# Two-layer graph GRU on a dense adjacency: the order of the gates and the closing of the last row in the last sweep

## The edit

The gates of a row follow the tile products of the next row throughout. For the last row, the sum that `acc2` already holds is folded into `left_m` during steps 10 and 11; its final products are then read from their bank by VectorE and ScalarE without the addition to `acc2`. The closing sums of the rows at steps 13 and 14 go to GpSimd. The order of the closing operations of the last rows on ScalarE and VectorE is rewritten.

```diff
-    GATES_AFTER = [[]] * 2 + [[k] for k in range(NB - 5)] + [[NB - 5, NB - 4], [NB - 3], [NB - 2]]
...
@@ gpsimd
+            for q in (2 * NB - 3, 2 * NB - 2):
+                k = gate_set(q)
+                pool.wait_ge(z_applied, q + 1)
+                pool.tensor_tensor(mix[k], mix[k], n_gate[k], ALU.add).then_inc(mix_summed, 1)
@@ tensor
                 late_products(row, before + [NB - 1])
-                for g in GATES_AFTER[k]:
-                    gate_products(1, NB + g)
+                if k >= 1:
+                    gate_products(1, NB + k - 1)
             gate_products(1, 2 * NB - 1)
@@ scalar
-            for k, (row, before) in enumerate(LAST):
+            for k, (row, before) in enumerate(LAST[:-1]):
                 cat_state(NB + k, row)
                 act.wait_ge(late_added, group[row, (before + [NB - 1])[0]] + 1)
                 act.wait_ge(cat_m, NB + k)
                 act.activation(m_up[HI, :], acc2[LO, row, :], ACT.Copy).then_inc(up_moved, 1)
-                for g in GATES_AFTER[k]:
-                    sigmoids(1, NB + g)
-                    tanh(1, NB + g)
+                if k >= 1:
+                    sigmoids(1, NB + k - 1)
+                    tanh(1, NB + k - 1)
+
+                if k == 10:
+                    act.activation(left_m[HI, :], acc2[LO, LAST[-1][0], :], ACT.Copy).then_inc(tail_moved, 1)
+
+            row, before = LAST[-1]
+            cat_state(2 * NB - 1, row)
+            act.wait_ge(tile_done, number[2, row, NB - 1])
+            act.wait_ge(cat_m, 2 * NB - 1)
+            act.activation(m_up[HI, :], late[group[row, before[0]] % 2][LO, :], ACT.Copy).then_inc(up_moved, 1)
+            sigmoids(1, 2 * NB - 2)
             sigmoids(1, 2 * NB - 1)
+            tanh(1, 2 * NB - 2)
             tanh(1, 2 * NB - 1)
@@ vector
             def second_layer_out(q, row):
                 k = gate_set(q)
                 res = resid[row // 8][:, row % 8, :]
-                step(dve.tensor_tensor(mix[k], mix[k], n_gate[k], ALU.add))
+                if 2 * NB - 3 <= q <= 2 * NB - 2:
+                    dve.wait_ge(mix_summed, q - 2 * NB + 4)
+                else:
+                    step(dve.tensor_tensor(mix[k], mix[k], n_gate[k], ALU.add))
...
-            for k, (row, before) in enumerate(LAST):
-                q, behind = NB + k, GATES_AFTER[k - 1] if k else []
+            for k, (row, before) in enumerate(LAST[:-1]):
+                q = NB + k
                 add_late(row, before + [NB - 1])
-                for g in behind:
-                    blend(NB + g, LAST[g][0])
+                if k >= 2:
+                    blend(q - 2, LAST[k - 2][0])
                 dve.wait_ge(n_done, cat_freed(q))
                 dve.wait_ge(up_moved, q + 1)
                 dve.tensor_tensor(cat_of(q)[HI, :], acc2[HI, row, :], m_up[HI, :], ALU.add).then_inc(cat_m, 1)
-                if k < NB - 1:
-                    for g in behind:
-                        second_layer_out(NB + g, LAST[g][0])
-                for g in GATES_AFTER[k]:
-                    candidate(1, NB + g)
-            second_layer_out(2 * NB - 3, LAST[NB - 3][0])
-            candidate(1, 2 * NB - 1)
-            for q in (2 * NB - 2, 2 * NB - 1):
-                blend(q, LAST[q - NB][0])
-                second_layer_out(q, LAST[q - NB][0])
+                if k >= 2:
+                    second_layer_out(q - 2, LAST[k - 2][0])
+                if k >= 1:
+                    candidate(1, q - 1)
+                if k == 11:
+                    dve.wait_ge(tail_moved, 1)
+                    step(dve.tensor_tensor(left_m[HI, :], acc2[HI, LAST[-1][0], :], left_m[HI, :], ALU.add))
+            row, before = LAST[-1]
+            q, dst = 2 * NB - 1, cat_of(2 * NB - 1)[HI, :]
+            dve.wait_ge(n_done, cat_freed(q))
+            dve.wait_ge(tile_done, number[2, row, NB - 1])
+            step(dve.tensor_tensor(dst, late[group[row, before[0]] % 2][HI, :], left_m[HI, :], ALU.add))
+            dve.wait_ge(up_moved, q + 1)
+            dve.tensor_tensor(dst, dst, m_up[HI, :], ALU.add).then_inc(cat_m, 1)
+            blend(q - 2, LAST[NB - 3][0])
+            candidate(1, q - 1)
+            second_layer_out(q - 2, LAST[NB - 3][0])
+            candidate(1, q)
+            blend(q - 1, LAST[NB - 2][0])
+            blend(q, row)
+            second_layer_out(q - 1, LAST[NB - 2][0])
+            second_layer_out(q, row)
```

More of the change, by code:

```diff
@@ L268, in adjacency_gru_two_layers @@
         out_ready = sem("out_ready")
+        mix_summed = sem("mix_summed")
+        tail_moved = sem("tail_moved")
         dve_step = sem("dve_step")
```

## What the kernel has to compute

```python
def _ggc(x, adj, W, wih, whh, bih, bhh):
    m = adj @ (x @ W)
    gi = m @ wih.T + bih
    gh = x @ whh.T + bhh
    i_r, i_z, i_n = jnp.split(gi, 3, axis=-1)
    h_r, h_z, h_n = jnp.split(gh, 3, axis=-1)
    r = jax.nn.sigmoid(i_r + h_r)
    z = jax.nn.sigmoid(i_z + h_z)
    n = jnp.tanh(i_n + r * h_n)
    return (1.0 - z) * n + z * x
h = jax.nn.relu(_ggc(x, adj, W1, wih1, whh1, bih1, bhh1))
return jax.nn.relu(_ggc(h, adj, W2, wih2, whh2, bih2, bhh2))
# and around it: h = relu(layernorm(x)); x = x + that result
```

## The kernel as it stood

| what | before |
|---|---|
| median of 3 runs | 939.23 us (938.71 to 939.36) |
| profiled execution, its own time | 939.09 us |
| span of the profile | 937.0 us |
| TensorE (PE) busy | 910.4 us, 97% |
| VectorE (DVE) busy | 610.2 us, 65% |
| ScalarE (ACT) busy | 110.4 us, 12% |
| GpSimd (POOL) busy | 237.6 us, 25% |

### One profiled run, no edit

One profiled execution on the slowest core, in us unless ns is written; L12 is line 12 of the kernel. 1 busy time (PEld: TensorE's weight loads), 2 busy tenths in 40 slices (PEclk: granted clock), 3 DMA queues, 4 the chain that ended last, 5 costly groups with the idle time before them and its releaser, 6 DMA issues.

```text
span 937.0 us, 14384 instructions
## 1 busy us (share of the span) xinstructions
PE 910.4 (97%) x5876; PEld 418.2 (45%) x5876; DVE 610.2 (65%) x939; ACT 110.4 (12%) x238; POOL 237.6 (25%) x311
## 2 busy tenths in 40 slices
PE   5899999999999999999999999999999999999996
PEld 1223334344443535454454645546455464653332
DVE  5411414265374848485876958779687897986887
ACT  3220100000101010101001010010100101002553
POOL 1200102032141413141432414324142252441000
PEclk9999999999999999999999999999999999999999
DMA  9999999999999999999999999999999999899992
GB/s 358 420 422 421 421 422 420 421 421 421 420 421 421 407 421 407 422 385 422 378 407 418 370 422 380 409 407 372 422 373 412 409 390 392 333 415 420 402 386 69
DMA packets 53634, 371.62 MB, mean 397 GB/s; under 512 B 5952, under 2 KB 8128, under 8 KB 8896
## 3 DMA queue, kind: packets, MB, share of 16 engines
q1 hardware_dynamic: 53568, 370.70, 97.3%
HBM read 368.58 MB, written 2.10 MB: 396 GB/s over the span
## 4 chain that ended last, share of the span: by engine, by line
PE 89%; DMA 8%; DVE 1%; issue 1%; SPq 0%; ACT 0%; DVEq 0%
PE low L410 35%; PE late L382 25%; PE up L382 20%; DMA ring<-adj_tiles 8%; PE late L433 5%; PE hr_ps L459 1%; PE hr_ps L456 1%; PE iz_ps L456 1%; PE up L456 1%; PE hr_ps L477 1%; PE up L459 0%; SPq L284 0%; SPq L280 0%; DVE sums L710 0%; DVE sums L721 0%
## 5 line engine op out<-in xcount | busy, mean ns | idle before, releaser
L382 PE MATMUL up<-ring,y 128*64 128x512 f32 x728 | 170.1, 603 | 15.5 <-DVE y L738 8.1
L382 PE MATMUL late<-ring,y 128*64 128x512 f32 x728 | 167.9, 596 | 0.8 <-DVE acc L644 0.8
L644 DVE TENSOR_TENSOR acc<-late,acc 128x512 f32<-128x512 f32 x136 | 93.5, 688 | 106.5 <-PE late L382 56.1
L410 PE MATMUL low<-ring,terms 128*64 128x256 f32 x864 | 157.5, 379 | 0.0
L346 POOL TENSOR_TENSOR terms<-y 128x256 f32<-128x256 f32 x108 | 92.5, 857 | 191.1 <-PE low L410 189.9
L655 DVE TENSOR_TENSOR sums<-ring 128x512 f32<-128x512 f32 x108 | 112.9, 1045 | 35.9 <-PE low L410 22.2
L410 PE MATMUL low<-ring,y 128*64 128x256 f32 x864 | 111.6, 379 | 0.0
L410 PE MATMUL low<-sums,y 128*64 128x256 f32 x864 | 111.6, 379 | 0.0
L410 PEld LDWEIGHTS low<-ring,terms 128*64 128x64 f32 x864 | 90.2, 137 | 46.7
L410 PE MATMUL low<-sums,terms 128*64 128x256 f32 x432 | 110.9, 379 | 0.0
L382 PEld LDWEIGHTS up<-ring,y 128*64 128x64 f32 x728 | 49.6, 137 | 109.7 <-issue 90.5
(11 more groups left out here) (107 smaller groups left out, 643.8 us busy)
## 6 DMA issues: line engine op xcount, KB each, us to landing
ring<-adj_tiles SPq DMA_DIRECT2D x302, 1024.0 KB, 11.8
hold<-adj_tiles SPq DMA_DIRECT2D x45, 1024.0 KB, 12.5
hold<-x_feat SPq DMA_DIRECT2D x2, 1024.0 KB, 11.1
out_feat<-hold SPq DMA_DIRECT2D x16, 128.0 KB, 5.1
hs<-x_tok SPq DMA_DIRECT2D x3, 384.0 KB, 14.4
cst<-consts SPq DMA_DIRECT2D x1, 518.0 KB, 7.0
hs<-x_tok SPq DMA_DIRECT2D x1, 512.0 KB, 11.9
hs<-x_tok SPq DMA_DIRECT2D x1, 256.0 KB, 6.0
```

Source lines behind the costliest of these rows:

```text
L382: last = pe.matmul(acc[half, :], st[:, c, cols], tile[:, c, :], start=first and c < 2, stop=True, skip_group_check=True)
L410: return pe.matmul(low[bank][half, part], st, moving, start=first, stop=True, skip_group_check=True)
L644: dve.tensor_tensor(acc2[:, row, :], late[g % 2][:, :], acc2[:, row, :], ALU.add).then_inc(late_added, 1)
```

## Expected

The prediction took TensorE to bound the kernel, so only the tail could move: 1.5 us saved on the path to the last gate products and 0.1 in the closing part, 1.6 off 939.23, or 937.6 us, range 936.8 to 938.8.

## Timing with the edit

Change in run time: -0.21%.

The changed kernel takes 937.0 us, the median of 15 runs, beside 939.28 for the kernel before in the same comparison: the ratio is 0.9979, with a 95% interval of 0.9971 to 0.9987. Of 939.28 us that is 2.0 us less, 1.2 to 2.7 by the interval; the two medians themselves lie 2.3 us apart.

A forecast was written before the change was run, and what follows sets the result against it.

The forecast's parts named there:

- TensorE's work up to the last products stays: Up to the last row's tile products: TensorE's products unchanged, so these should again end at 924.75 us.
- The path to the last gate products, 1.5 us saved: From the last tile products' end to the last gate products' start: 1.9 us instead of 3.4, 1.5 saved.
- The mechanism: Last row: VectorE and ScalarE arrive as in the steady stretch; the copy reads the bank directly while VectorE adds beside it.
- the term for ScalarE's lateness: After the last row's products: ScalarE's state copy ends some 0.2 us later, as in the steady stretch.
- The closing part stays almost whole, 0.1 us saved: From the last gate products' start to the last VectorE instruction's end: 6.7 us stays almost whole, 0.1 saved.
- the one trade that the forecast named: Closing part: VectorE sheds one sum of about 0.42 us, but then waits for GpSimd's sum of about 0.86.
- The step that failed: Closing part: counted 0.1 us saved, from one sum shed by VectorE and its wait for GpSimd's sum.
- The rival: gates that arrive before their messages: After three one-tile rows inside the sweep: TensorE stalls 1.2 us each, 3.6 in all, time 941.2; slower given 0.06.

## Afterwards

### Why the prediction was right, and where its parts were off

The main cause: the gates now follow evenly one row behind, which frees VectorE and ScalarE in time for the last row, and only then does the direct read of the bank shorten the path to the last gate products. That path, from the end of the last tile products to the start of the last gate products, fell from 3.37 to 1.75 us. In the kernel before, two rows' gates were caught up at step 13, and VectorE began on the last products 0.62 us late, ScalarE's copy 1.71 us; after the change they began 0.12 and 0.05 us behind the products. The even lag alone brought the path to 2.46 us and the kernel to 938.2 us beside 939.5 for the kernel before; the direct read alone left it at 3.30 and the kernel at 939.47 beside 939.5; both together gave 1.75.

**The forecast.** It was 937.6 us, 1.6 off, with 936.8 to 938.8 as the range. Measured were 937.0 us beside 939.28, by the ratio 2.0 us less (1.2 to 2.7). It gave the largest chance, 0.56, to a move within 0.2% and 0.38 to a larger gain. The ratio of 0.9979 is 0.21% less, so the larger gain came, but the interval reaches to both sides of that border: that it fell on this side is luck.

**TensorE's work up to the last products stays.** This held for what was changed. From the end of those products to the end of the last VectorE instruction it became 10.05 - 8.37 = 1.68 us less, beside 1.6 in the forecast. The forecast had the products end at 924.75 us again; in the profile after they end 0.53 us sooner, but an addition of the first layer, ahead of every changed instruction, is already 0.52 us sooner. Over the six kernels profiled here the end of the last products lies between 924.22 and 925.03 us, in no order that follows the edits: the kernel after has the first of these, and the same kernel with two sums moved back to VectorE the last. TensorE's waits for adjacency tiles in the first 400 us also differ, 7.8 us in the profile before and 5.9 after. Whether the 0.3 us between the traced 1.68 and the measured 2.0 is such scatter was not tested; 1.68 lies within the interval.

**The path to the last gate products, 1.5 us saved.** It was 1.62. The forecast added up ScalarE's lateness of 0.2 us, as in the steady rows, its copy of 0.63, VectorE's addition of 0.69 and 0.35 of handoffs, 1.9 in all; measured were 1.75. ScalarE began 0.05 us after the products. The rows of the kernel after show why (L328 is GpSimd's copy of a state, L813 the message addition of steps 13 and 14):

```profile
915.70 0.39 POOL L328 COPY cat_pair<-hs 64x256 f32<-64x256 f32 x1 [4.65 <-PE iz_ps L466]
...
915.71 0.93 DVE L813 TENSOR_TENSOR cat_pair<-acc,m_up 64x512 f32<-64x512 f32 x1
...
920.75 0.69 DVE L813 TENSOR_TENSOR sums<-acc,m_up 64x512 f32<-64x512 f32 x1
```

In step 14 no copy of GpSimd is left to run beside VectorE's addition, which takes 0.69 instead of 0.93 us, and what follows on VectorE and ScalarE comes 0.24 us sooner. The mechanism held and the term for ScalarE's lateness was 0.15 us too large. The path also changed engines, which the forecast did not have: ScalarE's copy ended at 924.86 us and VectorE's own first addition at 925.03, so VectorE's two additions set the start of the gate products. The first began 0.12 us after the products and took 0.69, the second followed 0.04 us behind it and took 0.69, and the gates started 0.21 us later: 1.75 in all.

**The closing part stays almost whole, 0.1 us saved.** From the start of the last gate products to the end of the last VectorE instruction the time went from 6.68 to 6.62 us, but not by the one trade that the forecast named, a sum moved from VectorE to GpSimd. With the even lag and the direct read but the old closing order this part took 7.05 us, 0.37 more than before: the direct read puts the blend of an earlier row behind the message, where it used to fill VectorE's wait for ScalarE; the candidate after it comes late, and ScalarE's tanh of that row then holds up the last row's sigmoid, which starts 0.45 us after the last gate products end instead of 0.07. With the new closing order, in which ScalarE takes the sigmoids ahead of that tanh, it took 6.74, 0.31 less; with the sums on GpSimd as well 6.62, 0.12 less. The step that failed is the one that counted only the sums. The two larger terms, which it left out, all but cancelled, and that the total still came close is luck. The trade itself was misread too: VectorE does not wait for GpSimd's sum. The sum was put at 0.86 and took 0.96 us, but it ended at 931.06, ahead of the blend it hides behind, whose second half was itself lengthened from 0.42 to 0.83 us and ended at 931.34.

**The rival: gates that arrive before their messages.** With the gates one row behind, TensorE might have had to stall for a message after each of the three one-tile rows, 3.6 us in all. It did not occur. The row ahead of a one-tile row is where it would show. The chain of the kernel after (start, us, what), L461 being the gate products:

```profile
867.18 0.43 PE hr_ps L461 x4
```

and its timeline at the same place:

```profile
865.42 0.93 DVE L813 TENSOR_TENSOR sums<-acc,m_up 64x512 f32<-64x512 f32 x1
```

The message is complete at 866.35 us, 0.83 us before the chain reaches that row's gates at 867.18; at the two other one-tile rows the margin is 0.83 and 0.84 us. From 853 to 920 us TensorE has no wait at all, before and after.

### What to carry to other kernels

A tail can be set by how late the small engines arrive, not only by what stands in its dependency chain: here an addition of 0.69 us could be removed without any gain, until the work queued ahead of it on ScalarE was moved. Look at the timeline for what each engine is still doing when the last big product ends, and spread a backlog over earlier steps where the big engine hides it. When an operation is taken off the path, look too at what used to run in its shadow; here a blend fell out of it, delayed a tanh on another engine, and cost 0.37 us until the sigmoids on the path were put ahead of that tanh.

### What the runs showed of the hardware

A VectorE operation with both inputs in SBUF and a GpSimd operation beside it delay each other, and in these rows the one that starts second pays. In the kernel after, the blend's second half began while GpSimd's sum ran and took 0.83 us; with the sum moved back to VectorE it took 0.42. The message addition took 0.93 us when it began 0.01 us behind GpSimd's copy, and 0.69 without one. They ended 0.28 us after the sum and 0.55 us after the copy, each 0.14 us less than they take alone, so they waited for most of what was left of GpSimd's instruction. The other way round, GpSimd's sum began 0.04 us behind the blend's first half, which kept its 0.42 us; the sum took 0.96 us, and 0.72 beside VectorE work that reads PSUM. The Trainium skill, page "SBUF — State Buffer", section "Who interferes with whom", says that a VectorE instruction with two SBUF inputs contends with a GpSimd instruction that reads SBUF, and that issue order decides who blocks. These rows agree.

ScalarE and VectorE read the two halves of one PSUM bank at the same time, each in the time that it takes alone: 0.59 us for the copy and 0.69 for the addition where they overlap, at 924.27 and 924.34 us of the kernel after, and 0.59 and 0.69 with the direct read alone, where the addition had ended (926.14) before the copy began (926.43). The Trainium skill, page "PSUM — Partial Sum Buffer", section "PSUM bank collisions raise a hardware error", says that two engines may use different quadrants of one bank at once. The overlapping rows agree.
